# Input and attention-output transposes on SyncE's DMA queue, norm weight folded into the output projection

### What does this kernel compute?

```python
# retention attention, H = 16 heads, DK = 64, DV = 128
q, k = rope(x @ Wq, x @ Wk); v = x @ Wv; g = x @ Wg      # x is layernorm(x)
o = retention(q, k, v)                                   # chunked scan, state S
rms = o * rsqrt(mean(o * o, -1) + 1e-5) * g_norm_w       # g_norm_w: one value per column of a head
attn = (rms * silu(g)).reshape(b, t, H * DV) @ Wo
x = x + layernorm(attn)
# then: h = bit_linear(layernorm(x), w1); depthwise conv, silu; bit_linear(., w2)
x = x + layernorm(ffn(layernorm(x)))
```

### What does the change do?

The transposes of blocks 3 to 31 of the normalized input (LNB into XT) and all those of the gated output (OT into OGT) become one transposing DMA each, issued by SyncE. TensorE's transposes and ScalarE's copies of them are gone; waits on them become waits on the DMA. GN is multiplied into the weights WO once, by VectorE in iteration 1.

```diff
+        def turn_ln(b):
+            s.wait_ge(a_ln1, b + 1)
+            s.wait_ge(t_pj, max(pjn[(b - 2, g)] for g in range(12)) + 1)
+            s.dma_start_transpose(
+                out=XT[:, (b % 2) * D:(b % 2 + 1) * D].rearrange(
+                    "p (c n) -> p c n", c=8), in_=LNB[:]
+                ).then_inc(d_ln[b % 2], 16)
+
+        def turn_g(b):
+            s.wait_ge(v_og, b + 1)
+            if b == 0:
+                s.wait_ge(v_kr, 2)
+            else:
+                s.wait_ge(t_wo, b)
+            s.dma_start_transpose(
+                out=OGT[:].rearrange("p (c n) -> p c n", c=16), in_=OT[:]
+                ).then_inc(d_gt[b % 2], 16)
...
         for i in range(0, NB + 1):
+            if has(i - 1):
+                turn_g(i - 1)
...
             if 2 <= i + 1 < NB:
                 spread_q(i + 1)
+            if i and has(i + 2):
+                turn_ln(i + 2)
...
         def proj(b, gi):
-            if gi == 0:
+            if gi == 0 and b < 3:
                 t.wait_ge(a_tb, tbo[("ln", b)])
+            elif gi == 0:
+                t.wait_ge(d_ln[b % 2], 16 * ln_no(b))
...
         def wo(b, k):
             if k == 0:
-                t.wait_ge(a_tb, tbo[("g1", b)])
+                t.wait_ge(d_gt[b % 2], 16 * (b // 2 + 1))
...
                 if b == 0:
-                    t.wait_ge(d_w[7], 16)
+                    t.wait_ge(v_wo, 1)
...
-            if wb:
-                t.wait_ge(v_og, i)
-                transp("g0", i - 1, OT[:, 0:1024])
...
-            if wb:
-                transp("g1", i - 1, OT[:, 1024:2048])
...
-            if i and has(i + 2):
-                t.wait_ge(a_ln1, i + 3)
-                transp("ln", i + 2, LNB[:])
...
             if g == 0 and b >= 1:
-                s.wait_ge(t_tb, tbo[("g1", b - 1)])
+                s.wait_ge(d_gt[(b - 1) % 2], 16 * ((b - 1) // 2 + 1))
                 s.wait_ge(v_ss, b)
...
-            if wb:
-                if i - 1 >= 1:
-                    s.wait_ge(t_wo, i - 1)
-                gev("g0", i - 1, OGT[:, 0:1024])
...
-            if wb:
-                gev("g1", i - 1, OGT[:, 1024:2048])
...
-            if i >= 1 and has(i + 2):
-                lnev(i + 2)
...
+            if i == 1:
+                v.wait_ge(d_w[7], 16)
+                for q in range(4):
+                    wo = v.tensor_scalar_mul(WO[:, 4096 * q:4096 * (q + 1)],
+                                             WO[:, 4096 * q:4096 * (q + 1)],
+                                             GN[:, 0:1])
+                wo.then_inc(v_wo, 1)
```

More of the change, by code:

```diff
@@ L177, in build_program @@
     a_ln1, t_pj, a_pj = sem("a_ln1"), sem("t_pj"), sem("a_pj")
+    d_ln = [sem("d_ln0"), sem("d_ln1")]
+    d_gt = [sem("d_gt0"), sem("d_gt1")]
+    v_wo = sem("v_wo")
     t_tb, a_tb = sem("t_tb"), sem("a_tb")
@@ L264, in has, with ln_no @@
         return 0 <= b < NB
+    def ln_no(b):
+        return (b - 3) // 2 + 1
     tbo = {}
@@ L270, in build_program @@
     for i in range(0, NB + 1):
-        for kind, b in (("g0", i - 1), ("g1", i - 1), ("s", i),
-                        ("ln", i + 2), ("k", i + 1)) if i else (
+        for kind, b in (("s", i), ("k", i + 1)) if i else (
                             ("k", 1), ("ln", 2)):
@@ L275, in build_program @@
                 tbo[(kind, b)] = len(tbo) + 1
-    TB2 = tbo[("g0", NB - 3)] - 1
+    TB2 = tbo[("k", NB - 2)]
     def tbank(o):
@@ L350, in build_program @@
     b7 = []
-    for i in range(NB - 2, NB + 1):
+    for i in range(NB - 3, NB + 1):
         for k in range(12):
[L353 to L357, removed]
+            if k == 10 and ("k", i + 1) in tbo:
+                b7.append(("tb", tbo[("k", i + 1)]))
             if (i, k) in xslot:
@@ L519, in prog_sync @@
         for i in range(0, NB + 1):
+            if has(i - 1):
+                turn_g(i - 1)
             if i == NB - 2:
-                s.wait_ge(t_tb, tbo[("ln", NB - 1)])
+                s.wait_ge(d_ln[(NB - 1) % 2], 16 * ln_no(NB - 1))
                 load_xq(0)
@@ L1090, in tev @@
             s.activation(dst, src, AF.Identity).then_inc(a_tb, 1)
[L1092 to L1099, removed]
         def spread(b):
@@ L1145, in norm1 @@
             s.wait_ge(d_x[b % 2], 16 * (b // 2 + 1))
-            if b >= 1:
+            if b >= 4:
+                s.wait_ge(d_ln[(b - 1) % 2], 16 * ln_no(b - 1))
+            elif b >= 1:
                 s.wait_ge(t_tb, tbo[("ln", b - 1)])
```

### What did one profiled run look like?

The page is one execution under the profiler, slowest core; times in us unless marked ns, Lnnn a source line. Parts: engine busy times, 40 slices in busy tenths (PEclk is TensorE's granted clock), DMA queues, the critical chain, the costliest instruction groups (busy, mean ns, idle before and its releaser), DMA issues.

```text
span 2089.4 us, 40875 instructions; the slowest of 8 cores (2079.1 to 2089.4 us)
## 1 busy us (share of the span) xinstructions
PE 1982.2 (95%) x12898; PEld 1050.6 (50%) x12898; DVE 1660.4 (79%) x2530; ACT 1265.7 (61%) x2028; POOL 400.4 (19%) x555
## 2 busy tenths in 40 slices
PE   3699999999999999999998889999999999999998
PEld 2365565645565555565555434444444444444553
DVE  3267767677888889999987798888888888888875
ACT  1566776756776766565667766555555555555551
POOL 1112222132323222323221100111101111110112
PEclk9899999999999999999999999999999999999999
DMA  9966656565767665666646222322233232312122
GB/s 183 174 131 167 163 153 168 148 181 164 213 185 206 184 211 161 182 166 181 173 122 196 83 50 43 75 46 55 58 61 61 46 77 42 63 43 46 41 61 71
DMA packets 232306, 252.52 MB, mean 121 GB/s; under 512 B 156427, under 2 KB 171019, under 8 KB 231583
## 3 DMA queue, kind: packets, MB, share of 16 engines
q1 hardware_dynamic: 213679, 200.10, 33.1%
q0 software_dynamic: 18416, 49.81, 14.6%
HBM read 201.60 MB, written 50.34 MB: 121 GB/s over the span
## 4 chain that ended last, share of the span: by engine, by line
PE 76%; DVE 6%; issue 5%; DMA 5%; ACT 3%; DVEq 2%; SPq 1%; POOL 1%; ACTq 0%; POOLq 0%
PE PS L752 22%; PE PS L1016 18%; PE PS L892 16%; PE PS L858 9%; PE PS L744 4%; PE PS L843 2%; DMA WBIG<-wv 2%; PE PS L795 1%; PE PS L801 1%; DMA WST<-w1t 1%; PE PS L773 1%; PE PS L813 1%; DMA X<-x 1%; DVEq L1424 1%; DVE QKS L1535 1%
## 5 line engine op out<-in xcount | busy, mean ns | idle before, releaser
L752 PE MATMUL PS<-WBIG,XT 128*128 128x512 bf16 x2560 | 610.1, 383 | 21.3 <-DMA WBIG<-wv 11.1
L752 PEld LDWEIGHTS PS<-WBIG,XT 128*128 128x128 bf16 x2560 | 245.6, 99 | 281.8 <-issue 33.7
L1016 PE MATMUL PS<-WBIG 128*128 128x512 fp8e4 x1536 | 360.7, 379 | 9.4 <-DVE WBIG L1731 9.4
L892 PE MATMUL PS<-WST,WBIG 128*128 128x512 bf16 (+2 forms) x1280 | 249.2, 339 | 9.8 <-DVE RP L1544 5.1
L858 PE MATMUL PS<-WBIG,OGT 128*128 128x512 bf16 x1024 | 243.7, 381 | 8.0 <-ACT OSQ L1083 6.6
L1016 PEld LDWEIGHTS PS<-WBIG 128*128 128x128 bf16 x1536 | 149.5, 98 | 187.8 <-issue 13.8
L892 PE MATMUL PS<-XL,WBIG 128*128 128x512 bf16 x1024 | 239.5, 379 | 0.9 <-DVE RP L1544 0.9
L1194 ACT ACTIVATE QKS<-PS,CB,CW 128x510 f32<-128x510 f32 (+2 forms) x192 | 139.5, 727 | 129.3 <-PE PS L892 127.9
L1535 DVE SCALAR_TENSOR_TENSOR QKS<-PS,CW,QKS 128x510 f32<-128x510 f32 (+2 forms) x192 | 131.6, 685 | 72.7 <-ACT QKS L1194 72.6
L892 PEld LDWEIGHTS PS<-WST,WBIG 128*128 128x128 fp8e4 x1280 | 124.4, 98 | 120.1 <-issue 15.3
L1070 ACT ACTIVATE GS<-PS 128x512 bf16<-128x512 f32 x124 | 73.9, 597 | 145.1 <-PE PS L752 143.2
(11 more groups left out here) (151 smaller groups left out, 3217.5 us busy)
## 6 DMA issues: line engine op xcount, KB each, us to landing
WST<-w1t SPq DMA_DIRECT2D x64, 512.0 KB, 5.4
WST<-w2t SPq DMA_DIRECT2D x64, 512.0 KB, 5.0
XL<-x SPq DMA_DIRECT2D x32, 512.0 KB, 7.8
X<-x POOLq DMA_DIRECT2D x32, 512.0 KB, 6.8
x1s<-X SPq DMA_DIRECT2D x32, 512.0 KB, 3.3
CTB<-tq SPq DMA_DIRECT2D x31, 512.0 KB, 4.2
CTB<-tk SPq DMA_DIRECT2D x30, 512.0 KB, 5.6
xqs<-XQ SPq DMA_DIRECT2D x32, 256.0 KB, 2.3
```

Source lines behind the costliest of these rows:

```text
L752: mm = t.matmul(bank(n % 2), XT[:, (b % 2) * D + c * 128: (b % 2) * D + (c + 1) * 128], W[:, c * wm + off:c * wm + off + 512], start=(c == ...
L892: mm = t.matmul(hbank(st)[:, 0:n2], W1F[:, c * 4096 + k * 128: c * 4096 + (k + 1) * 128], xqf(w, c, 0, n2), start=(c == 0), stop=(c == 7))
L1016: mm = t.matmul(obank(o)[0:m, hf * 512:(hf + 1) * 512], yblk(w, j, c, 1)[:, 0, :], W2F[:, c * 1024 + hf * 512: c * 1024 + (hf + 1) * 512], ...
```

### How long did it take before?

| | |
|---|---|
| time, median of 3 runs | 2091.84 us |
| profiled execution: span of the slowest core | 2089.4 us (cores 2079.1 to 2089.4) |
| TensorE busy, whole span | 1982.2 us (95%) |
| VectorE, ScalarE, GpSimd busy | 1660.4, 1265.7, 400.4 us |
| stretch 100 to 1100 us: TensorE, VectorE, ScalarE busy | 980.57, 816.26, 669.38 us |
| same stretch: granted TensorE clock, DMA share | 1.00, 0.62 |
| chain that ended last | TensorE 76%, VectorE 6%, issue 5%, DMA 5% |

### Faster or slower?

Slower: a run takes 1.2% more time than it did.

| | before | after |
|---|---|---|
| median | 2090.83 us (2088.07 to 2097.7, 4 runs) | 2116.15 us (2113.43 to 2117.8, 4 runs) |
| ratio after / before | | 1.0115, 95% interval 1.0100 to 1.0131 |
| profiled execution: its own time, span of the slowest core | span 2089.4 us | 2114.89 us, span 2113.0 us |
| spans of the eight cores, mean | 2083.4 us | 2104.5 us |

The change made the kernel slower by 25 us (1.2%). In some executions the cores of one die ran at a lower granted clock; times and ratios here are of the other executions alone. Where one core's trace would mislead, means of the eight cores are compared.

The account below looks back on a forecast made before the run. The prediction took TensorE to bound the attention part, busy 980.57 of 1000 us. From 2092 us it took 55 for transposes leaving TensorE and added 10 for multiplications and growing waits: 2047 us, range 2025 to 2200.

Parts of the forecast that it names:

- giving 10 back: Attention part: some 10 us returned for the output weights' four multiplications on VectorE and for waits that grow.
- the side that was held at 0.40: Whole kernel: slower by over 0.5%, chance 0.40.
- 9.0 us of room: OT: VectorE finishes it at 480.07 us, ScalarE writes the next output into it from 489.06 us.
- the plain rate: OT's DMA: plain 512 KB transfers landed in a median 3.3 us (store) to 7.8 us (load).
- The way that was named for a slower end: OT's transpose lands in 15.6 us; ScalarE and TensorE stall 31 times 6.6, or 205 us; 2242 us, two in five or nearly.
- Its wait in SyncE's ordered queue: Normalized input's transposing DMA: half OT's size, about half an iteration to land, its wait holding nothing needed soon.

Follow-up runs that it names:

- run 80: Not a label, but part of "run 80 us earlier": the changed kernel with one more transposing DMA, issued at about 27 us; 2113.37 us, ratio 1.0108.

### Why was the prediction wrong?

The forecast was faster, 2047 us from 2092, by taking 55 us of transposes off TensorE and giving 10 back. Measured were 2116 us, 1.2% slower. The time lies inside the stated range, on the side that was held at 0.40, but it came there by another way than the one that the 0.40 was given for.

**The main cause** is two costs paid once, at 105 to 160 us, which together set the cores back by 22.6 us in the mean, read at the start of VectorE's last multiplication of OT for block 2. With block 0's output turned by TensorE and the weight multiplications left out, and the later blocks of both tiles still turned by DMA, the kernel was level with the one before (ratio 1.0006, 0.9992 to 1.0019). Nothing was left to set against the two costs: the 12.3 us won up to block 10 went again in the 11.6 us lost from there to block 28.

- *Block 0's transpose, 12 us.* Its DMA took 11.40 us to issue and 19.1 us to land. ScalarE, which must not overwrite OT before, waited 13.4 us, and TensorE 10.6 us. The transpose runs beside the 4 MB load of the output weights. With that load held back until the transpose had landed it was issued in 1.57 us and landed in 5.7 us, and the next transpose, beside the load, took 22.9 us. A transpose run 80 us earlier as a warm-up did not help (14.27 us to issue).
- *The weight multiplications, 10 us.* They take VectorE 4.87 us, but VectorE comes to them at 145.15 us, behind the scaling of block 1's output, and TensorE needs the weights from 140.8 us on. It waited 9.38 us. With the multiplications left out the kernel took 2101.8 us, ratio 1.0062.
- *TensorE's clock, inside both.* The granted clock was 0.50 from 128 to 132 us, behind the first stall, and 0.62 from 150 to 154 us, behind the second, where it was 1.00 from 104 to 116 us. Eight projection matmuls took 3.62 us there in place of 1.89, so the first stall cost some 1.7 us on top of its idle time; eight matmuls of the output projection behind the second took 3.30 us, 1.4 us more than later.

The steps of the prediction, one by one:

1. *"In the attention part TensorE sets the pace."* This step failed for more than half of the part. It was read from the mean busy time of 100 to 1100 us (980.57 of 1000 us). Up to 400 us it holds: TensorE is busy 100 of 100 us in each window. From 500 us on, where weights are being quantized, VectorE is busy 86 to 95 of 100 us, and TensorE's small idle times there already ended with VectorE's masks. With seven of eight of the moved transposes simply left out of the kernel before, 12 us were gained in all (ratio 0.9942): 9.2 us from block 2 to 10 and nothing from block 12 to 28. From block 10 to 28 VectorE's idle time stayed at 66 us in that kernel, while TensorE's rose from 14.0 to 30.4 us. What sets the pace there is VectorE with the weight and input tiles that it waits for. This is read from the traces, as no run gave VectorE less to do.
2. *The transposes that leave are 37.8 and 18.3 us, in all 55 us.* This term was mis-sized as well. The busy time of a group of eight transposes is 0.61 us, but the matmul behind it starts 0.44 us after the group's start (480.32 and 480.76 us in the kernel before), while the last transposes end. That is one transpose in 56 ns, so 24 of them hold TensorE 1.34 us per iteration, not 1.83. Measured in the changed kernel were 1.3 to 1.6 us per iteration in blocks 3 to 6. Even where TensorE sets the pace the 55 us would have been 40.
3. *The multiplications of the output weights cost a few microseconds, once.* The busy time was right (4.87 us); that TensorE would be waiting for the end of them was not asked. The 10 us that were given back for them and for all waits that grow were 22.6 us by block 2 alone.
4. *ScalarE leaves the transpose 9.0 us of room, and at the plain rate it fits, just.* Right for the usual block: medians of 5.5 us for 512 KB and 3.3 us for 256 KB. The room was read from a steady iteration and the medians from the whole run, and block 0 is neither. The way that was named for a slower end, every landing overrunning by 6.6 us, did not come; its 2242 us also lay outside the stated range, which ended at 2200. A landing overran the room in single blocks: of the 27.5 us that ScalarE waited for transposes, in five waits, 13.4 were block 0's.
5. *"Its wait in SyncE's ordered queue should hold nothing that is needed soon."* This failed. The transposes stand ahead of the weight tiles that VectorE waits for, and the changed kernel loses 11.6 us from block 10 to 28, where the kernel before, with most of its transposes left out, loses nothing. The loss is VectorE's idle time, 66.3 us before and 77.6 us after in the mean of the cores; of it 15.6 and 29.9 us ended with the landing of a weight tile. With only the normalized input turned by DMA 9.2 us were lost there. With its transpose issued behind the weight loads 6.2 us were lost, and the kernel took 2106.54 us. So the order of the queue carries a third to a half of the loss. The rest came with DMA engines busy 78% in place of 62% of the stretch; that it comes from them was not tried alone.

The queue's order also worked the other way round. At block 28 of the kernel after, the transpose stood behind stores that waited for VectorE. Timelines of SyncE's queue and of ScalarE there:

```profile
1079.26 9.37 SPq L461 DMA_DIRECT2D w8s<-WT  x2
1088.79 5.46 SPq L442 DMA_TRANSPOSE OGT<-OT  x1
...
1096.40 0.60 ACT L1099 ACTIVATE OT<-PS 128x512 bf16<-128x512 f32 x1 [7.79 <-DMA OGT<-OT]
```

OT was ready at 1081.4 us, and the transpose was issued 7.4 us later. ScalarE waited 7.79 us, and the cores were 4.2 us further behind at block 29.

The sum by the mean of the cores: 22.6 us lost by block 2, 12.3 won by block 10, 11.6 lost by block 28, 4.2 lost at block 29, and 5 won from there to the end, which makes 21 us. The medians of the slowest core moved by 25. Against the forecast, the gain of 55 us came to 12.3 up to block 10, and the 10 us given back came to 38, of which 5 returned at the end; what returned them was not looked into.

### What carries over to other kernels?

Read who sets the pace window by window, not over a whole part: transposes taken off TensorE were worth their full 1.3 us per iteration in one stretch and nothing in the next. For a cost that moves to a DMA, look at the worst moment of the program, here the first block beside the last 4 MB of weights, and at what stands ahead of and behind it in an ordered queue. A one-off setup costs what its first reader waits, not what it is busy: here 9.4 us for 4.9 us of work, and behind the wait TensorE ran some microseconds at its lower clock.

### What did the runs show of the hardware?

- A transposing DMA moves small packets. The packets under 512 B rose from 156,427 to 253,611, by 97,184, and the bytes of the queue that SyncE issues to by 24.39 MB, so about 250 B each. The queue's packets took 41.2% of 16 engines over 2113.0 us in place of 33.1% over 2089.4 us, 2864 us more. That is 117 us per MB added against 55 us per MB before, twice the engine time per byte.
- Two sizes give the rate: 512 KB landed in 5.5 us and 256 KB in 3.3 us, so the second 256 KB took 2.2 us, about 119 GB/s, or 0.28 us per 128x128 block. The Trainium skill, in "VectorE: DVE Perf Modes", section "The three transpose paths", has 1309 ns for one 128x128 bf16 block by DMA. If that were the price of each block in a large transpose, 16 of them would be an estimated 20.9 us; the trace does not bear that reading out, as the 16 blocks of OT landed in 5.5 us. In "DMA: Bandwidth & Descriptors", section "Latency and other measured facts", the Trainium skill gives a transposing DMA an effective 261 GB/s with a non-contiguous middle dimension; the increment measured here is less than half of that, on DMA engines that were busy with other transfers.
- Beside the 4 MB load that GpSimd issues, a transpose is hit far harder than a plain 512 KB load. Between 60 and 130 us of the changed kernel such loads landed in medians of 8.7 to 9.8 us, the transpose of 512 KB in 19.1 us, and one of 256 KB in 22.9 us in the kernel that loaded the output weights late. Plain transfers of 32 KB were hit too: eight of them beside the same load landed in 14.9 us in the median, and in 1.9 us in the changed kernel, after the load. SyncE's queue was held 11 to 14 us by the issue of the transpose alone, where the median was 3.1 us for 512 KB and 1.25 us for 256 KB.
- The transposes that met the load landed just behind it, at 126.6 us where the load landed at 125.4 us in the changed kernel, and at 151.3 against 150.4 us in the kernel with the late load.
- TensorE's granted clock was 0.50 (1.2 of 2.4 GHz) from 128 to 132 us, after TensorE had stood idle for 10.60 us, and 0.93 from 132 to 136 us.
